# Three small operands padded to 128 rows, a top-k round over 49 slots, a dummy product moved

## The diff under test

`cbias`, `up_rows`, `tiny`, `up_sb` and `wt` get 128 rows. GpSimd fills the added rows before anything else reads them: zeros in `cbias`, `up_sb` and `wt`, ones in `up_rows`; `tiny` holds its value in all 128 rows. The semaphore that counts these fills goes to 11. The second round of `take` reads and writes slots 1 to 49 only, and slot 0 of `rem2` is set to the mark for "taken" once, at the start. One dummy product of the last steps stands ahead of the up product of the last tile but one, where it stood behind it. The products of one row (`ones_row`) in the prologue stay as they are.

```diff
@@ -91,10 +91,10 @@
         wsim_scale = sb("wsim_scale", [P, 2, 4])
         wab = sb("wab", [P, 4, D])
         cpart = sb("cpart", [1, 3, D], BF16)
-        cbias = sb("cbias", [3, D], BF16)
-        up_rows = sb("up_rows", [3, P], BF16)
+        cbias = sb("cbias", [P, D], BF16)
+        up_rows = sb("up_rows", [P, P], BF16)
         down_sb = sb("down_sb", [P, KD, S])
-        up_sb = sb("up_sb", [S, D])
+        up_sb = sb("up_sb", [P, D])
         ident = sb("ident", [P, P])
         neg_half = sb("neg_half", [P, T])
         minus_one = sb("minus_one", [P, 1])
@@ -116,7 +116,7 @@
         raw = sb("raw", [P, 2, T, P], I32)
         inv = sb("inv", [P, CA, P], BF16)
         mask = sb("mask", [P, 2, T, P], F16)
-        tiny = sb("tiny", [3, 1], BF16)
+        tiny = sb("tiny", [P, 1], BF16)
         rdeg = sb("rdeg", [P, 2])
         aggn = sb("aggn", [P, D])
         xs_cur = sb("xs_cur", [P, 2, D])
@@ -168,7 +168,7 @@
         half4, half2 = sel[:, 0:4], sel[:, 4:6]
         coef = sb("coef", [P, S])
         w = sb("w", [P, S])
-        wt = sb("wt", [S, P])
+        wt = sb("wt", [P, P])
         up_keep = sb("up_keep", [P, D])
         out_sb = sb("out_sb", [P, 2, D])
 
@@ -280,7 +280,7 @@
             def spread_bias():
 
                 sp.wait_ge(cpart_step, 5)
-                sp.dma_start(cbias[:], cpart[:]).then_inc(bias_in, 16)
+                sp.dma_start(cbias[0:3], cpart[:]).then_inc(bias_in, 16)
 
             def load_raw(t, b):
 
@@ -330,14 +330,14 @@
             load_first_raw()
             load_quarter(0)
             load_quarter(1)
-            sp.wait_ge(filled, 8)
+            sp.wait_ge(filled, 11)
             load_cur(0, 0)
             load_raw(1, 1)
             load_quarter(2)
             load_quarter(3)
             load_cur(1, 1)
             sp.dma_start(down_sb[:], down_t.rearrange("(c p) s -> p c s", p=P)).then_inc(expert_in, 16)
-            sp.dma_start(up_sb[:], up).then_inc(expert_in, 16)
+            sp.dma_start(up_sb[0:S], up).then_inc(expert_in, 16)
             load_raw(2, 0)
             spread_bias()
             for ready in xs_ready:
@@ -353,11 +353,14 @@
             pool.memset(neg_half[:], -0.5).then_inc(filled, 1)
             pool.memset(up_rows[:], 1.0).then_inc(filled, 1)
             pool.memset(tiny[:], 2.0 ** -100).then_inc(filled, 1)
+            pool.memset(cbias[:], 0.0).then_inc(filled, 1)
+            pool.memset(up_sb[:], 0.0).then_inc(filled, 1)
+            pool.memset(wt[:], 0.0).then_inc(filled, 1)
             pool.memset(hi[:, :, D:D + 2], 1.0).then_inc(filled, 1)
             pool.memset(x_cur[:], 0.0).then_inc(filled, 1)
             pool.memset(ones_row, 1.0).then_inc(filled, 1)
             pool.memset(ones[:], 1.0).then_inc(filled, 1)
-            pool.wait_ge(filled, 8)
+            pool.wait_ge(filled, 11)
             pool.affine_select(out=ident[:], in_=ident[:], compare_op=ALU.not_equal, fill=1.0, base=0,
                                pattern=[[-1, P]], channel_multiplier=1).then_inc(ident_ready, 1)
 
@@ -716,7 +719,9 @@
 
             def keep_wt(t):
                 act.wait_ge(wt_done, t + 1)
-                act.copy(wt[:], wt_ps if t < T - 1 else last_wt_ps).then_inc(wt_ready, 1)
+                if t == 0:
+                    act.wait_ge(filled, 11)
+                act.copy(wt[0:S], wt_ps if t < T - 1 else last_wt_ps).then_inc(wt_ready, 1)
 
             def step(i, b, live):
                 if i == T - 1:
@@ -822,6 +827,7 @@
         def _(dve):
             dve.memset(xs[:, T - 1, :], 0.0).then_inc(zeroed, 1)
             dve.memset(minus_one[:], -1.0).then_inc(zeroed, 1)
+            dve.memset(rem2[:, :, 0:1], TAKEN).then_inc(zeroed, 1)
 
             def mask_first(part):
                 c = slice(0, CH) if part == 0 else slice(CH, T)
@@ -948,12 +954,12 @@
                     others[2]()
                 for h in hs:
                     dve.wait_ge(steps[sb_], n[h])
-                    n[h] = signal(dve.max(best[:, h, 8:16], rem1[:, h]), sb_)
+                    n[h] = signal(dve.max(best[:, h, 8:16], rem1[:, h, 1:S]), sb_)
                 for h in hs:
                     if h == 0:
                         at_least(dve, taken_ready, t)
                     dve.wait_ge(steps[sb_], n[h])
-                    last = dve.match_replace(rem2[:, h], best[:, h, 8:16], rem1[:, h], TAKEN)
+                    last = dve.match_replace(rem2[:, h, 1:S], best[:, h, 8:16], rem1[:, h, 1:S], TAKEN)
                     if h < HEADS - 1:
                         signal(last, sb_)
                 if hs[-1] == HEADS - 1:
@@ -1130,7 +1136,7 @@
                                            stop=(k == KD - 1))
                     mm.then_inc(folded, 1)
             def fold_bias():
-                pe.wait_ge(filled, 8)
+                pe.wait_ge(filled, 11)
                 pe.matmul(up_ps[0:1, 0:D], ones_row[:, 0:1], bc_in, start=True, stop=False)
                 for c in range(4):
                     mm = pe.matmul(up_ps[0:1, 0:D], b_in[:, c:c + 1], wc_in[:, c], start=False, stop=(c == 3))
@@ -1299,8 +1305,8 @@
                     pe.wait_ge(drop_ready, T - 1)
                     keep_warm(16)
                     turn_w(i - 2)
+                    keep_warm(1)
                     ascend(i - 2)
-                    keep_warm(1)
                     return
                 if i == T + 1:
                     turn_w(i - 2)
```

## The computation

```python
mask = (adj > 0)                                  # 3327 x 3327
agg = mask @ ln(x) / max(deg, 1)
x = x + relu(concat([ln(x) @ W_self + b_self, agg @ W_nb + b_nb]) @ W_comb + b_comb)
q = ln(x) @ W_q                                   # 8 heads, 2 halves
sim = einsum("pbnhd,hkpd->pbnhk", q, keys)        # 128 keys for each half
sx, sy = top_k(sim[0], 16), top_k(sim[1], 16)
scores, idx = top_k(sx[:, None] + sy[None, :], 16)
h = softmax(scores) * gelu(ln(x) @ down_embed[idx])
x = x + h @ up_embed[idx]
```

## The kernel as it stood

| | before |
|---|---|
| median of 3 runs | 448.88 us (448.63 to 449.27) |
| profiled execution, own time | 449.3 us |
| span in its profile | 447.5 us |
| VectorE (DVE) busy | 429.7 us, 96% |
| TensorE (PE) busy | 415.6 us, 93% |
| ScalarE (ACT) busy | 350.7 us, 78% |
| GpSimd (POOL) busy | 343.2 us, 77% |
| chain that ended last, by engine | DVE 83%, PE 8%, issue 2%, DMA queue 2%, DMA 2%, ACT 1%, POOL 1% |

### Its profile

How to read it: one execution, slowest core, us unless ns; L and a number is a source line. 1 busy time by engine, 2 the same in 40 slices (tenths; PEclk the granted TensorE clock), 3 DMA queues, 4 the chain that set the end, 5 groups by cost and what they waited for, 6 DMA issues and landing times.

```text
span 447.5 us, 11190 instructions
## 1 busy us (share of the span) xinstructions
PE 415.6 (93%) x2719; PEld 293.6 (66%) x2719; DVE 429.7 (96%) x3067; ACT 350.7 (78%) x635; POOL 343.2 (77%) x849
## 2 busy tenths in 40 slices
PE   1699999999999999999999999999999999997726
PEld 1579577766776677667766776677667766774214
DVE  5698989999999999999999999999999999999995
ACT  3856548898889888988898889888988898856551
POOL 4647175788888888889888978898889788977864
PEclk9999999999999999999999999999999999999868
DMA  8993724354235424542454235423542360000001
GB/s 279 382 421 110 310 67 154 135 178 159 68 153 190 161 68 152 189 158 73 150 190 168 67 144 189 161 74 146 190 169 65 145 214 26 25 1 12 13 12 37
DMA packets 21072, 62.70 MB, mean 140 GB/s; under 512 B 2395, under 2 KB 16526, under 8 KB 17806
## 3 DMA queue, kind: packets, MB, share of 16 engines
q1 hardware_dynamic: 21006, 61.98, 39.7%
HBM read 55.42 MB, written 3.41 MB: 131 GB/s over the span
## 4 chain that ended last, share of the span: by engine, by line
DVE 83%; PE 8%; issue 2%; SPq 2%; DMA 2%; ACT 1%; POOL 1%; POOLq 0%; ACTq 0%; DVEq 0%
DVE rest L919 23%; DVE s L914 18%; DVE s L924 16%; DVE rem L956 8%; DVE rem L946 8%; DVE top L951 5%; DVE top L937 3%; DMA raw<-in_adj_t 2%; PE sim_ps L1269 2%; PE sim_ps L1148 1%; PE agg_ps L1219 1%; PE agg_ps L1218 1%; PE agg_ps L1159 1%; PE agg_ps L1169 1%; SPq L256 1%
## 5 line engine op out<-in xcount | busy, mean ns | idle before, releaser
L1219 PE MATMUL agg_ps<-hi,mask 128*128 128x257 f16 x650 | 146.7, 273 | 0.0
L1218 PE MATMUL agg_ps<-lo,mask 128*128 128x256 f16 x625 | 140.1, 273 | 0.0
L919 DVE MATCH_REPLACE8 rest<-s,sim_sb 128x128 f32<-128x128 f32 x416 | 110.6, 282 | 0.0
L914 DVE MAX8 s<-sim_sb 128x8 f32<-128x128 f32 x416 | 90.1, 283 | 1.1 <-ACT sim_sb L679 1.1
L924 DVE MAX8 s<-rest 128x8 f32<-128x128 f32 x416 | 90.4, 284 | 0.0
L679 ACT ACTIVATE sim_sb<-sim_ps,wsim_scale 128x512 f32<-128x512 f32 x104 | 71.1, 683 | 22.1 <-PE sim_ps L1269 22.1
L1269 PE MATMUL sim_ps<-wsim_hi,x2t_hi 128*128 128x512 f16 x208 | 79.7, 383 | 1.2 <-ACT sim_sb L606 0.7
L1269 PE MATMUL sim_ps<-wsim_lo,x2t_hi 128*128 128x512 f16 x208 | 79.3, 381 | 0.0
L1219 PEld LDWEIGHTS agg_ps<-hi,mask 128*128 128x128 f16 x650 | 65.1, 100 | 7.5
L1218 PEld LDWEIGHTS agg_ps<-lo,mask 128*128 128x128 f16 x625 | 61.2, 98 | 7.0
L1269 PE MATMUL sim_ps<-wsim_hi,x2t_lo 128*128 128x512 f16 x208 | 62.3, 381 | 0.0
(11 more groups left out here) (167 smaller groups left out, 872.8 us busy)
## 6 DMA issues: line engine op xcount, KB each, us to landing
raw<-in_adj_t SPq DMA_DIRECT2D x25, 1664.0 KB, 7.2
x_cur<-in_x SPq DMA_DIRECT2D x25, 128.0 KB, 6.9
out_x<-out_sb SPq DMA_DIRECT2D x25, 128.0 KB, 6.3
xs_cur<-xs SPq DMA_DIRECT2D x24, 128.0 KB, 7.1
xs<-in_x SPq DMA_DIRECT2D x3, 768.0 KB, 7.4
x<-in_wq_t SPq DMA_DIRECT2D x4, 512.0 KB, 12.8
raw<-in_adj_t SPq DMA_DIRECT2D x2, 832.0 KB, 9.0
x<-in_keys_t SPq DMA_DIRECT2D x4, 256.0 KB, 13.6
```

Source lines behind the costliest of these rows:

```text
L914: done = [signal(dve.max(best[k][:, 0:8], sim_sb[:, b, q]), sb_) for k, q in enumerate(rows)]
L919: done[k] = signal(dve.match_replace(rest[:, k], best[k][:, 0:8], sim_sb[:, b, q], TAKEN), sb_)
L1218: pe.matmul(agg_ps[b][:, 0:D], mask[:, b, c], lo[:, c], start=False, stop=False)
L1219: mm = pe.matmul(agg_ps[b][:, 0:D + 1], mask[:, b, c], hi[:, c, 0:D + 1], start=(c == 0), stop=(c == T - 1))
```

## Measured

The edit hardly moved the run time (-0.38%).

The changed kernel took 447.43 us (median of 7 runs, 446.89 to 447.80) against 448.88 us before: a ratio of 0.9962, 95% interval 0.9952 to 0.9972, so 0.28% to 0.48% less. The profiled execution took 447.4 us itself, with a span of 445.6 us.

What follows compares the result with a forecast made beforehand. The prediction took VectorE, busy for 96% of the span, to set the time where most of the change acts. Top-k 0.4, end 0.4 and prologue 0.3 us made 1.1 us less: 447.8 us, range 446.8 to 449.0.

Steps and rivals of the forecast that it cites:

- What TensorE gains in the middle is hidden: Between the prologue and the last two tiles: VectorE sets the time, so TensorE's gains there do not shorten it.
- The top-k term: Second top-k round: one value less in 208 MATCH_REPLACE8 and 208 MAX8, about 1 ns each, gives 0.4 us.
- the forecast's way to a slower kernel: VectorE reads 49 values from an odd start 5 ns slower in 416 instructions: 2.1 us added, 450.2 us; slower 0.08.
- The prologue term: Prologue, where TensorE is the chain: three products behind three-row ones each get 0.1 us shorter, 0.3 us together.
- The end: Last weights' transposition starts near 442.75 us, not 443.18: dummy moved into the wait, no pause behind up product; 0.4 us.

## Looking back

### Why the prediction was right about the time and wrong about the middle

The time came out at 447.43 us where 447.8 us was forecast, in the range and faster. The main cause is another than the one that led the sum. **In every tile the bias and the addend to the degree (3 rows each) and the up product (50 rows) made TensorE take 14.90 us, 0.08 us longer than VectorE's 14.82 us, and the padding to 128 rows took that away.** With all the padding and nothing else the kernel took 0.26% less (interval 0.15% to 0.37%); with only the second top-k round cut from 50 to 49 slots it took the same (ratio 0.9999, interval 0.9989 to 1.0009).

**"What TensorE gains in the middle is hidden" failed.** The prediction took VectorE's 96% and its rows without idle time as proof that it set the pace of every tile. It did until tile 16. TensorE lagged by 0.08 us a tile: its similarities, as ScalarE copied them, were ready 0.99 us ahead of VectorE's first MAX8 at tile 4 and 0.03 us ahead at tile 19, and from tile 17 on VectorE waited in every tile. The changed kernel saves 0.54 us of waiting there. The wait was about 0.08 us and so shorter than the part of a MAX8's recorded time that overlaps the next one; neither the idle time nor the chain of waits could show it. Three signs were in the trace of before: the copy of the similarities ended 0.03 us ahead of its MAX8 at 404.46 us and 0.51 us ahead at 226.12 us; the four MAX8 in front took 0.84 us instead of 0.78 us; and from 303.0 to 317.9 us the products of TensorE were busy for all 14.90 us, just as VectorE was, so neither was shown to have time to spare. The test that decides is added work: two transpositions done twice, 0.22 us of TensorE more in each tile, made the kernel before 1.2% slower (tiles of 15.11 to 15.14 us) and left the changed kernel at 447.34 us. The Trainium skill, Perfetto Trace Analysis, section Optimization Strategy, says that a kernel can have several regimes in which the most-contended engine changes; this trace agrees, with the change at tile 17. The Trainium skill, Perfetto Trace Analysis, section Identifying the Most-Contended Engine, judges VectorE by its occupancy and has the most-contended engine optimized first; here VectorE stood at 96%, and shortening it alone gave a ratio of 0.9999.

**The top-k term (0.4 us for one value less in each instruction) has the right rate and the wrong condition.** Per value about 1 ns is saved: for 16 instructions the tile fell by 14 ns on average (tiles 7 to 15, the change against before), which is 0.36 us over 26 tiles, and nothing was lost to the odd start (slots 1 to 49), the forecast's way to a slower kernel. But it counts only if TensorE keeps up. With the shorter round and no padding the long tiles began at tile 13 in place of 17, and nothing was gained. With the padding in place, the whole change has a middle (first MAX8 of tile 1 to the end of the last top-k) 0.48 us shorter than the padding alone, 375.44 against 375.92 us in one profile each; the medians, 447.43 and 447.81 us, have intervals that overlap. About 0.3 us of that 0.48 us may not be the shorter round itself: a pause of 0.29 us from start to start near 97 us (0.21 us as recorded idle time), which the profile puts down to "issue", stands at the same instruction in all five kernels with the 50-slot round and in none of the three with 49 slots. One such row each, of the kernel before and of the kernel with the 49-slot round and nothing else (the first match behind four MAX8):

```profile
98.04 0.09 DVE L946 MATCH_VALUE_LOAD rem<-top,cand 128x8 f32 x1 [0.21 <-issue]
```

```profile
97.28 0.08 DVE L947 MATCH_VALUE_LOAD rem<-top,cand 128x8 f32 x1
```

The kernels with 49 slots also have one instruction more on VectorE's list, the fill of slot 0, and the two were not tried apart; the cause of this pause stays open. It also gave TensorE time: without it, in the kernel with the shorter round alone, the lead at tile 4 was 0.62 us in place of 0.99 us, and at 0.08 us a tile that difference alone is worth some four tiles.

**The prologue term (0.3 us) was half of what it is.** The forecast took the 0.1 us behind a short product alone, for the three short products of the prologue. There is a pause ahead of each too. Before, then after; the middle row is the addend:

```profile
35.41 0.27 PE L1222 MATMUL agg_ps<-lo,mask 128*128 128x256 f16 x1
35.62 0.17 PE L1216 MATMUL agg_ps<-tiny,up_rows 3*128 3x1 bf16 x1
35.72 0.28 PE L1218 MATMUL agg_ps<-lo,mask 128*128 128x256 f16 x1
```

```profile
34.93 0.27 PE L1228 MATMUL agg_ps<-lo,mask 128*128 128x256 f16 x1
35.04 0.17 PE L1222 MATMUL agg_ps<-tiny,up_rows 128*128 128x1 bf16 x1
35.07 0.27 PE L1224 MATMUL agg_ps<-lo,mask 128*128 128x256 f16 x1
```

From start to start, the product in front of the addend kept its place for 205 ns and then 109 ns, the addend 105 ns and then 28 ns. Each of the three products gave 0.17 to 0.21 us, 0.6 us in all. VectorE's first MAX8 of tile 1 started at 62.23 to 62.66 us in four kernels whose bias and addend have 3 rows, and at 61.79 and 61.96 us in the two with 128 rows and no added work, 0.6 us earlier by the means.

**The end (0.4 us) gave 0.2 us, and by another part.** The forecast had the dummy product, moved ahead of the up product, and the lost pause behind that product give 0.4 us together. Padding the up product alone shortens the end by 0.2 us: the distance from it to the dummy behind it falls from 308 to 216 ns, and that between the dummy's own two rows from 213 to 109 ns. Moving the dummy alone made no difference (ratio 1.0005, interval 0.9994 to 1.0016). In the changed kernel's profile TensorE's clock rose from 1.2 to 2.4 GHz 2.2 us after the last top-k, against 0.1 us in that of the kernel before; the warm-up products ended later and the first transposition started 0.23 us later, counted from there. In the profile of the changed kernel with 0.22 us of TensorE added to each tile, where the clock rose 1.0 us ahead of that point, the whole forecast 0.4 us was there.

So one term that was left out (0.54 us) and one that was too small (0.6 us for 0.3 us) made up for an end that gave half. That the sum came within 0.4 us of the time is in part luck.

**Where a short operand costs time.** In the steady tiles the six distances from start to start around the bias, the addend and the up product fell by 0.09 to 0.10 us each, one by 0.08 us, where TensorE does not wait for another engine: 0.56 us a tile. In the timeline of TensorE of the kernel before, the bias (L1245), the up product (L1289, recorded as two rows) and the next similarity (L1269) stand as in the first fence, in the changed kernel as in the second (L1251, L1295, L1275), and with only the up product padded as in the third (L1249, L1293, L1273):

```profile
408.50 0.28 PE L1245 MATMUL ob_bank<-cbias,up_rows 3*128 3x256 bf16 x1
408.71 0.70 PE L1289 MATMUL up_ps<-up_sb,wt 50*128 50x256 f32 x2
409.34 0.39 PE L1269 MATMUL sim_ps<-wsim_hi,x2t_hi 128*128 128x512 f16 x1
```

```profile
301.56 0.27 PE L1251 MATMUL ob_bank<-cbias,up_rows 128*128 128x256 bf16 x1
301.71 0.70 PE L1295 MATMUL up_ps<-up_sb,wt 128*128 128x256 f32 x2
302.25 0.38 PE L1275 MATMUL sim_ps<-wsim_hi,x2t_hi 128*128 128x512 f16 x1
```

```profile
406.33 0.28 PE L1249 MATMUL ob_bank<-cbias,up_rows 3*128 3x256 bf16 x1
406.54 0.70 PE L1293 MATMUL up_ps<-up_sb,wt 128*128 128x256 f32 x2
407.07 0.38 PE L1273 MATMUL sim_ps<-wsim_hi,x2t_hi 128*128 128x512 f16 x1
```

From the bias to the similarity it took 0.84 us before and 0.69 us after in this tile, in which TensorE waits a little for the copied weights; without such a wait it is 0.54 us. With only the up product padded it is 0.74 us. The recorded lengths (0.28 and 0.27 us, 0.70 and 0.70 us) do not show it, the starts do. The Trainium skill, TensorEngine Tiling (Array Packing), section Key Properties, says that changing the tiling mode drains TensorE. A pause of about 0.1 us stands at each change between 3 and 128 rows and from 50 to 128 rows, as a drain would give, but no row of the trace tells the mode. Nor is it all of it. The two rows of the up product are 320 ns apart before and 218 ns after without a wait, yet 320 ns in every tile of the kernel with only the up product padded, where both have 128 rows and the bias ahead of them 3, and in every second tile of the changed kernel, where the first of them waited. So this pause goes with a late start of the first (155 or 208 ns behind the bias in place of 109 ns), not with its own 50 rows, and the padding of the up product by itself saves only the 92 ns behind it. Why the load of a short operand is held up stays open.

### What to carry to other kernels

An engine with no recorded idle time is not proven to set the pace: where two engines have nearly equal periods, follow the slack of their hand-over from tile to tile, and look at starts, not at recorded lengths. A product over 3 rows in a stream of full ones cost some 0.2 us here and one over 50 rows 0.1 us, and zeros in the unused rows cost nothing that the times show. Add a small known load to the engine that is said to be hidden: 0.22 us a tile cost 1.2% in one kernel and nothing in the other, which told more than the shares of busy time did.

### What the runs showed of the hardware that was not expected

- A 3-row bfloat16 product among products of 128 rows lengthened the distance between starts on both of its sides, by 77 to 99 ns each, and a 50-row float32 product the distance behind it, by 92 ns, with nearly unchanged recorded lengths.
- A VectorE wait of 0.06 us between two MAX8 left no idle time in the profile, as a MAX8 of 128 values is recorded with 0.28 us and the next starts 0.19 us after it.
- In eight profiles of the same end, TensorE's granted clock rose from 1.2 to 2.4 GHz anywhere from 1.0 us ahead of the last top-k's end to 2.2 us behind it, with 2.7 or 2.8 us of idle time ahead of the same warm-up products; it moved the end by up to 0.2 us.
